# SyncE's order of issue and the shape of the value matmuls in a fused attention and expert kernel

## The diff under test

SyncE's loop over the units now issues the next unit's row of maxima first, then the unit's part of x, the operands three units ahead, and the store of the unit before. TensorE's value matmuls of a step, one for each of four heads, go over all 512 columns at once, between the two pairs of score matmuls; they were two sets over 256 columns, one between the pairs and one behind the second pair.

```diff
--- before.py
+++ after.py
@@ -266,12 +266,12 @@
                             store_part(b, a)
                     send_row(0)
                     for u in range(UNITS):
+                        if u + 1 < UNITS:
+                            send_row(u + 1)
                         if u:
                             load_x(u)
                         if u + 3 < UNITS:
                             load_unit(u + 3)
-                        if u + 1 < UNITS:
-                            send_row(u + 1)
                         if u:
                             store(u - 1)
                     store(UNITS - 1)
@@ -322,19 +322,16 @@
                         nc.tensor.matmul(psS[at % 3][:], ks[r, n, t * P:(t + 1) * P], qs[r, n, g % HALF],
                                          start=True, stop=True).then_inc(s_sready, 1)
 
-                    def values(i, half):
+                    def values(i):
                         u, t = i // ST, i % ST
-                        if half == 0:
-                            pe.wait_ge(s_sfree, s_at["exp", u, t, G - 1] + 1)
-                            if t == 0 and u:
-                                pe.wait_ge(s_ocopy, u)
-                        k, cols = u % UN, slice(half * S // 2, (half + 1) * S // 2)
+                        pe.wait_ge(s_sfree, s_at["exp", u, t, G - 1] + 1)
+                        if t == 0 and u:
+                            pe.wait_ge(s_ocopy, u)
+                        k = u % UN
                         for g in range(G):
-                            last = nc.tensor.matmul(psO[32 * g:32 * g + 32, cols], va[:, u // UN * ST + t, k * VW:k * VW + 32],
-                                                    pr[:, t % 2, g, cols], start=(t == 0 and half == 0), stop=(t == ST - 1),
-                                                    skip_group_check=True)
-                        if half:
-                            last.then_inc(s_pv, 1)
+                            last = nc.tensor.matmul(psO[32 * g:32 * g + 32], va[:, u // UN * ST + t, k * VW:k * VW + 32],
+                                                    pr[:, t % 2, g], start=(t == 0), stop=(t == ST - 1))
+                        last.then_inc(s_pv, 1)
 
                     pe.wait_ge(s_id, 5)
                     for n in range(NT):
@@ -358,19 +355,16 @@
                         if u + 2 < UNITS:
                             max_scores(u + 2, t, 0)
                         if i:
-                            values(i - 1, 0)
+                            values(i - 1)
                         scores(u, t, 2)
                         scores(u, t, 3)
-                        if i:
-                            values(i - 1, 1)
                         if t == 2 and u:
                             turn_out(u - 1)
                         if u + 2 < UNITS:
                             max_scores(u + 2, t, 1)
                         if t == 0 and u + 1 < UNITS:
                             turn_max(u + 1)
-                    values(STEPS - 1, 0)
-                    values(STEPS - 1, 1)
+                    values(STEPS - 1)
                     turn_out(UNITS - 1)
 
                 @block.vector
```

## What the kernel has to compute

```python
# x: (4, 512, 512), ctx: (4, 512, 128); QH 32 query heads, KVH 8 key heads, G = 4, D = 16
def xattn(q, k, v):
    qh = q.reshape(b, s, KVH, G, D).transpose(0, 2, 3, 1, 4)
    kh = k.reshape(b, s, KVH, D).transpose(0, 2, 1, 3)
    vh = v.reshape(b, s, KVH, D).transpose(0, 2, 1, 3)
    attn = softmax(einsum('bkgsd,bktd->bkgst', qh, kh) / sqrt(D))
    return einsum('bkgst,bktd->bkgsd', attn, vh)      # then back to (b, s, 512)

x = x + xattn(layernorm(x), ctx, ctx)
x = x + ffn(layernorm(x))     # 8 experts (512 -> 352 -> 512, gated), top 2, and a shared one
```

## Baseline

| what | value |
|---|---|
| median of 3 runs | 979.18 us (975.67 to 988.68) |
| profiled execution, its own time | 972.41 us |
| its span in the profile | 970.7 us |
| first and last row of maxima taken by ScalarE | 65.0 and 457.2 us |
| granted TensorE clock, mean of the execution | 0.933 of full speed |
| TensorE, VectorE, ScalarE, GpSimd busy | 81%, 54%, 48%, 45% |
| TensorE busy in 200 to 300 us | 85.78 us |
| VectorE busy in 200 to 300 us | 78.84 us |
| ScalarE busy in 200 to 300 us | 69.26 us |
| DMA share in 200 to 300 us | 0.43 |

### Its profile

One profiled execution on the slowest core, in us unless ns is written; L12 is line 12 of the kernel. 1 busy time (PEld: TensorE's weight loads), 2 busy tenths in 40 slices (PEclk: granted clock), 3 DMA queues, 4 the chain that ended last, 5 costly groups with the idle time before them and its releaser, 6 DMA issues. The chain is left out here.

```text
span 970.7 us, 17626 instructions
## 1 busy us (share of the span) xinstructions
PE 786.2 (81%) x5808; PEld 369.9 (38%) x5809; DVE 525.2 (54%) x889; ACT 464.1 (48%) x903; POOL 432.5 (45%) x324
## 2 busy tenths in 40 slices
PE   2459898798879787979585898988989889898891
PEld 1312222222222222222153454555555555555550
DVE  8978898879678696977185322222222222222220
ACT  4527787667667585868543222332322232222320
POOL 5658757576867757685000566112111121111211
PEclk9999999989789897999877999999999999999997
DMA  7651444525254463536383777444333443434355
GB/s 251 204 200 57 122 119 135 141 78 140 79 143 104 107 144 96 141 88 161 78 267 140 235 195 198 74 76 75 65 66 65 76 67 65 73 65 77 65 104 157
DMA packets 86357, 116.34 MB, mean 120 GB/s; under 512 B 39960, under 2 KB 51224, under 8 KB 86192
## 3 DMA queue, kind: packets, MB, share of 16 engines
q0 software_dynamic: 19248, 53.96, 26.0%
q1 hardware_dynamic: 66480, 61.42, 21.4%
q10 hardware_dynamic: 576, 0.26, 0.1%
HBM read 65.50 MB, written 54.18 MB: 123 GB/s over the span
## 5 line engine op out<-in xcount | busy, mean ns | idle before, releaser
L408 DVE TENSOR_REDUCE nmax<-psM 128x2 f32<-128x1024 f32 x256 | 301.9, 1220 | 64.7 <-PE psM L299 64.3
L483 ACT ACTIVATE pr<-psS 128x512 f32<-128x512 f32 x512 | 276.2, 592 | 108.5 <-PE psS L322 106.4
L984 POOL DMA_INDIRECT sum_scratch<-yo,num x55 | 85.9, 1561 | 287.3 <-ACT yo L1119 279.3
L333 PE MATMUL psO<-pr,va 128*32 128x256 f32 x2048 | 173.1, 412 | 7.9 <-ACT ot L497 7.1
L1035 PE MATMUL psH<-W,xh 128*128 (+1 forms) x440 | 143.2, 332 | 23.0 <-issue 20.5
L1035 PE MATMUL psU<-W,xh 128*128 (+1 forms) x440 | 143.3, 332 | 0.0
L299 PE MATMUL psM<-ks,qs 48*128 48x512 f16 x512 | 111.3, 419 | 28.3 <-DVE ob L422 20.2
L322 PE MATMUL psS<-qs,ks 49*128 49x512 f16 x512 | 110.0, 407 | 27.7 <-DMA qs<-nrow 27.7
L1106 ACT ACTIVATE sg<-psH 128x352 f32<-128x352 f32 x55 | 25.5, 464 | 205.8 <-PE psU L1035 205.8
L1225 DVE CAST num<-xt 128x1 int32<-128x1 f32 x55 | 8.4, 153 | 201.8 <-DMA sum_scratch<-yo,num 201.8
L558 POOL TENSOR_TENSOR W<-wst,w_scale 128x1408 f16<-128x1408 f32 (+2 forms) x36 | 71.9, 1998 | 102.5 <-DMA wst<-in_L_ffn_w_dram 96.5
(11 more groups left out here) (137 smaller groups left out, 917.0 us busy)
## 6 DMA issues: line engine op xcount, KB each, us to landing
xt<-slots_in_scratch SPq DMA_DIRECT2D x55, 258.0 KB, 2.6
wst<-in_L_ffn_w_dram POOLq DMA_DIRECT2D x16, 704.0 KB, 10.2
slots_in_scratch<-zrow POOLq DMA_DIRECT2D x32, 322.5 KB, 6.9
q_scratch<-W SPq DMA_DIRECT2D x12, 512.0 KB, 4.6
qs<-q_scratch SPq DMA_DIRECT2D x64, 96.0 KB
slots_in_scratch<-xn SPq DMA_DIRECT2D x16, 258.0 KB, 4.1
W<-in_x_dram SPq DMA_DIRECT2D x16, 256.0 KB, 8.1
ob<-in_x_dram SPq DMA_DIRECT2D x32, 128.0 KB, 2.3
```

The lines of the kernel that those rows point to most:

```text
L333: last = nc.tensor.matmul(psO[32 * g:32 * g + 32, cols], va[:, u // UN * ST + t, k * VW:k * VW + 32], pr[:, t % 2, g, cols], start=(t == 0 ...
L408: nc.vector.tensor_reduce(to, psM[:, at % 2], AX.X, ALU.max, negate=True).then_inc(s_mfree, 1)
L483: nc.scalar.activation(pr[:, t % 2, g], psS[at % 3][:], ACT.Exp, scale=SCALE / Q_SCALE).then_inc(s_sfree, 1)
L984: nc.gpsimd.indirect_dma_start(out=sum_d, out_offset=bass.IndirectOffsetOnAxis(ap=num[:, i % 2].bitcast(U32), axis=0), in_=yo[:, i % 2], i ...
```

## Timing with the edit

The edit cost 5.7% of the run time.

| | before | after |
|---|---|---|
| median, same chip | 983.93 us | 1,039.85 us |
| ratio | | 1.057 (95% interval 1.046 to 1.068) |
| first to last row of maxima, profiled execution | 65.0 to 457.2 us | 65.1 to 529.3 us |
| granted clock in that stretch | 0.93 | 0.89 |

The kernel became 5.7% slower. The ratios in this document leave out executions more than 1.5% above the fastest of the same kernel. The profiled execution of the change took 1,052.74 us, more than its median, so its totals are read beside its time and not as the difference of the medians. Nearly all of the loss lies in the attention: from the first row of maxima to the last it takes 464.2 us and not 392.2 us, 72.0 us of the 80.3 us between the two spans (1,051.0 and 970.7 us). The granted clock is the clock that TensorE was given, as a share of full speed.

What follows compares the result with a forecast made beforehand. VectorE was taken to pace undisturbed attention units. Some 4 us back from the value matmuls, 0 to 5 us lost to the later second pair, and rows 2 gained or up to 10 lost sum to about zero: 981 us, range 958 to 1000.

Steps and rivals of the forecast that it cites:

- VectorE sets the pace of an undisturbed unit: Attention: eight reductions, 9.8 us, and about 1.1 us of normalising on VectorE pace units whose stores stand 11.3 us apart.
- The step on the value matmuls: TensorE in attention: one piece saves about 18 us of work, some 4 us of time; later second pair loses 0 to 5.
- The 1.0 us for a step's value matmuls in one piece: TensorE in attention: one piece estimated at 1.0 us a step, against 1.14 us for two sets over 256 columns.
- The gain of 4 us: TensorE in attention: where the clock is low TensorE sets the pace, so shorter value matmuls may give back some 4 us.
- The step on the rows: SyncE's queue: row 3.7 us earlier, operands 1.4 to 4 us later; most of 27.7 us stays, 2 gained or 10 lost.
- The forecast's way to 943 us: Attention: operands land in time, row waits (27.7 us) and low clock (some 9 us) vanish; faster by over 2% got 0.17.
- each of the nine waits for a row: TensorE in attention: nine waits for the row of maxima, 27.7 us together, each near a large weight load of GpSimd.

## Review

### Why the prediction was wrong

It forecast 981 us, no change within 2%; the kernel took 1,039.85 us, 1.057 of the time before. The main cause is two losses that act side by side, each shown by its part alone. One is SyncE's order: with each row of maxima issued ahead of the operand loads, and the value matmuls left in halves, the kernel took 1.028 of the time before, since the operand loads then stand behind SyncE's wait for the row, and TensorE waited 48.6 us for operands, for which it had not waited once in the trace of before. The other is the whole block of value matmuls: with it alone the kernel took 1.023, since an undisturbed unit of four steps takes 12.05 us and not 11.28 us. The product is 1.052, inside the interval of the whole change, 1.046 to 1.068. In the traces, of one execution each, the time from the first to the last row of maxima grew by 72.0 us with both parts. In them TensorE's waits for DMA grew by 33.1 us (60.8 against 27.7), its new waits for exponentials came to 19.5 us, and it was busy 21.1 us longer, at a granted clock of 0.89 and not 0.93; these three make 73.7 us.

- That VectorE sets the pace of an undisturbed unit, with units 11.3 us apart, was read rightly for the kernel before. It stopped being so under the change, and that was not carried through.
- The step on the value matmuls mis-sized its loss: a second score pair 0.4 us later was to cost 0 to 5 us in all. The chain from values to second pair to exponentials to next values was not added up against VectorE's 11.28 us. In the trace after, a plain step comes to 2.61 us by this chain, where two such steps of an undisturbed unit took 2.36 and 2.22 us before, and the step in which ScalarE also takes a row and copies the result out comes to 3.26 us and not 2.98 us. The step with normalising, in which TensorE waits for VectorE, comes to 3.57 us and not 3.71 us. So a unit takes 12.05 us, 0.77 us more, which times 31 is 24 us.
- The 1.0 us for a step's value matmuls in one piece was right, 1.00 us measured, but not a gain of the shape: two sets over 256 columns back to back took 1.01 us. The gain of 4 us that was hoped for where the clock is low was not told apart in any run.
- The step on the rows had the mechanism right, that the wait would pass from the row to the operands, and missed the size: "2 us gained or up to 10 lost". With SyncE's order alone changed, all waits for DMA came to 58.7 us and not 27.7 us, which is 31.0 us, and TensorE's work in the stretch took 10.1 us longer at a lower granted clock (0.89 against 0.93). The step took one weight load as the pattern, in which SyncE was already late, the row stood to gain 3.7 us and the operands to lose only some 1.4 us. In a unit away from the weight loads the row gains 0.31 us, and the issue of the last operand load ends 4.83 us after the row was made and not 0.30 us, so 4.5 us later. The step named up to 4 us for such units and did not price it; the operands had no such slack, as in one of them, without a new transfer of GpSimd, TensorE waited 0.68 us. With SyncE issuing operands, row and part of x in this order, no wait for operands appeared, and the time was not told from that of before.
- The forecast's way to 943 us, that the rows' waits vanish and the operands land in time, had one half: 2.3 us of the rows' 27.7 us stayed in the change. But the waits for operands took more than the rows' waits gave back.
- The reading that each of the nine waits for a row stood near a large weight load holds for eight. The ninth, 1.0 us at 465.25 us, ended 38 us after the last weight load was asked for.

The Trainium skill, "DMA: Bandwidth & Descriptors", section "Queues, rings and completion order", says that each DMA engine takes turns between the queues that have work for it, a packet at a time, and that on each DMA engine the descriptors of a queue are consumed in order, though a later one may finish first. The order within SyncE's queue agrees with the traces: with the row issued first TensorE waits last for the operands (until 152.25 us, behind a row that let it go at 146.57 us), with the operands issued first for the row alone. Of the turns little is seen. With SyncE's order alone changed, GpSimd asked for three fills of 322.5 KB at 133.65 us; SyncE issued the two 2 KB transfers of a row from 136.22 us, 0.11 us ahead of two 704 KB weight loads; and the row let TensorE go only at 146.57 us, when GpSimd had the first of those weights. The measurement decides: in such a burst a small transfer can be as late as a large one.

What stays open: how far the waits for operands and the longer unit feed each other (72.0 us of stretch in the change against 42.1 and 33.3 us for the parts, so 75.4 us together, from one trace each), and which of its neighbours the whole block hurts most when it stands behind the second pair, where the unit took 11.90 us. Only the waits of the engines were read there.

### What to carry to other kernels

In a queue with one order of issue, putting first a transfer that must wait for its data makes everything behind it wait as well; before moving it, look at how long the queue will stand in front of it and how much slack each transfer behind has. Here, away from the weight loads, the row went 0.31 us earlier and the operands 4.5 us later. When work off the critical path is merged into a longer block, add up the loop from that block through the next engine back to it, with the extras of the worst step, and compare it with the pace-setter's time for a unit: here 12.05 us against 11.28 us, though no engine had more to do. A wait of TensorE that moves from one buffer to another brings its lower clock with it: 0.89 in the attention with SyncE's order alone changed, against 0.93 before.

### What the runs showed of the hardware

Two sets of four-head value matmuls over 256 columns hold TensorE for 1.01 us back to back, as one set over 512 columns does (1.00 us), but 0.57 us each when score matmuls stand between them. Beside three 322.5 KB fills and a pair of 704 KB weight loads even the smallest transfer of SyncE can come late: a row, two transfers of 2 KB, let TensorE go 10.35 us after it was issued, and the operands asked for 2.9 us behind it let TensorE go only at 152.25 us, 5.7 us after the first weights had landed.
